# A gated convolution on 32 images: the order of squares, maxima and the last stores

### What is the reference?

```python
x = x + conv_ref(gn(x), w1, b1, wk, bk, b_adap, w_fuse, b_fuse)    # x: 32 x 128 x 96 x 96, float32

def gn(v):         # 32 groups of 4 channels, mean and variance over 4 x 96 x 96
    return (v - mean) / sqrt(var + 1e-5)

def conv_ref(x, w1, b1, wk, bk, b_adap, w_fuse, b_fuse):
    f = relu(conv1x1(x, w1, b1))                                   # 128 -> 32 channels
    pooled = x.reshape(N, C, 3, H // 3, 3, W // 3).max(axis=(3, 5))
    g = relu(conv1x1(pooled, w1, b1))
    W_dyn = wk * g + bk                                            # a 3x3 depthwise filter per image
    y = depthwise_conv3x3(f, W_dyn, padding=1) + b_adap
    return conv1x1(y, w_fuse, b_fuse)                              # 32 -> 128 channels
```

### What was edited?

Three things are moved. On ScalarE the first square of a step comes after s and the second after `fields`, and the total of even steps comes ahead of s. On VectorE each maximum comes one add later, so a half's third maximum is taken in the next step. Of the last three halves, which were stored in three groups each, half 61 is now stored in one transfer.

```diff
--- before.py
+++ after.py
@@ -40,7 +40,7 @@
 
 
 GROUPS = 3
-GROUPED = 3
+GROUPED = 2
 GPIX = CPIX // GROUPS
 
 
@@ -423,14 +423,14 @@
                 if ahead and t % HALVES == 1:
                     total(t + AHEAD - 1)
                 take_f(t)
+                if ahead and t % HALVES == 0:
+                    total(t + AHEAD - 1)
+                take_st(t)
                 if t + AHEAD < STEPS:
                     square(t + AHEAD, 0)
-                take_st(t)
-                if ahead and t % HALVES == 0:
-                    total(t + AHEAD - 1)
+                take_fields(t)
                 if t + AHEAD < STEPS:
                     square(t + AHEAD, 1)
-                take_fields(t)
 
         @block.vector
         def _(dve):
@@ -499,11 +499,13 @@
                 nc.vector.scalar_tensor_tensor(part, c_banks(h, g)[:, :, 0:GPIX], zbias[:], part, ALU.add,
                                                ALU.add).then_inc(c_added, 1)
 
+
             def strips(t, j):
-                if t + AHEAD < STEPS:
-                    strip_maximum(t + AHEAD, j)
-                    if j == 2 and (t + AHEAD) % HALVES == 1:
-                        pool_maxima((t + AHEAD) // HALVES)
+                h, s = (t + AHEAD, j - 1) if j > 0 else (t + AHEAD - 1, 2)
+                if AHEAD < h < STEPS:
+                    strip_maximum(h, s)
+                    if s == 2 and h % HALVES == 1:
+                        pool_maxima(h // HALVES)
 
             take_ref(0)
             for h in range(HALVES):
```

### Where does the old version spend its time?

One profiled execution on the slowest core, in us unless ns is written; L12 is line 12 of the kernel. 1 busy time (PEld: TensorE's weight loads), 2 busy tenths in 40 slices (PEclk: granted clock), 3 DMA queues, 4 the chain that ended last, 5 costly groups with the idle time before them and its releaser, 6 DMA issues.

```text
span 726.7 us, 14467 instructions
## 1 busy us (share of the span) xinstructions
PE 644.5 (89%) x5794; PEld 265.5 (37%) x5794; DVE 684.9 (94%) x582; ACT 575.2 (79%) x702; POOL 573.7 (79%) x421
## 2 busy tenths in 40 slices
PE   1798999999999999999999998899998899999994
PEld 0333333343333334333333333333333333343341
DVE  6799999999999999999999999899899999899955
ACT  5877888888888888888888887788788788688730
POOL 6889888988888898888888977778877788788700
PEclk9999999999999999999999999999999999999998
DMA  9999999999999999999999999999999999999978
GB/s 355 422 422 429 429 425 429 430 422 434 426 431 430 428 431 428 431 429 428 430 431 429 429 425 432 431 430 428 428 430 430 431 427 430 414 417 350 408 311 305
DMA packets 25794, 303.51 MB, mean 418 GB/s; under 512 B 2624, under 2 KB 7552, under 8 KB 8448
## 3 DMA queue, kind: packets, MB, share of 16 engines
q1 hardware_dynamic: 25584, 302.46, 98.5%
q10 hardware_dynamic: 144, 0.13, 0.1%
HBM read 151.59 MB, written 150.99 MB: 416 GB/s over the span
## 4 chain that ended last, share of the span: by engine, by line
DVE 49%; DMA 31%; issue 6%; PE 5%; DVEq 0%; ACT 0%
DVE x_sb L499 28%; DVE strip_max L461 19%; DMA x_sb<-x_in 15%; DMA x_out<-x_sb 15%; PE c_ps L611 2%; PE ab_ps L588 1%; PE ab_ps L599 1%; DVE tapsel L487 1%; PE ab_ps L571 1%; DVE tapw L492 1%; DVE fbias L482 0%; DVE ref L472 0%; DVEq L70 0%; PE c_ps L618 0%; PE c_ps L627 0%
## 5 line engine op out<-in xcount | busy, mean ns | idle before, releaser
L499 DVE SCALAR_TENSOR_TENSOR x_sb<-c_ps,zbias,x_sb 128x1536 f32<-128x1536 f32 x190 | 342.1, 1800 | 10.7 <-PE c_ps L611 10.7
L461 DVE TENSOR_REDUCE strip_max<-x_sb 128x3 f32<-128x1536 f32 x192 | 332.4, 1735 | 0.2 <-DMA x_sb<-x_in 0.2
L306 POOL TENSOR_TENSOR sums<-sums,x_sb 128x1152 f32<-128x1152 f32 x120 | 317.2, 2643 | 13.2 <-POOL sums L306 0.4
L373 ACT ACTIVATE squares<-x_sb,ref 128x2304 bf16<-128x2304 f32 x128 | 282.6, 2208 | 45.5 <-DVE ref L472 26.6
L611 PE MATMUL c_ps<-fields,tapw 32*128 32x384 f32 x1520 | 182.7, 533 | 15.4 <-DVE x_sb L499 11.3
L306 POOL TENSOR_TENSOR sums<-x_sb 128x1152 f32<-128x1152 f32 x60 | 159.7, 2662 | 35.5 <-DMA x_sb<-x_in 35.5
L571 PE MATMUL ab_ps<-x_sb,w_fold 128*32 128x480 f32 (+2 forms) x1536 | 157.6, 536 | 4.1 <-ACT fields L409 1.2
L397 ACT ACTIVATE f_sb<-ab_ps,fbias 128x480 f32<-128x480 f32 (+1 forms) x192 | 119.6, 634 | 50.3 <-PE ab_ps L571 44.8
L588 PE MATMUL ab_ps<-f_sb,stw 128*32 128x392 f32 x1152 | 145.5, 514 | 1.3 <-ACT f_sb L397 1.3
L599 PE MATMUL ab_ps<-s_sb,const_sb 32*128 32x384 f32 x1152 | 137.6, 487 | 1.7 <-ACT s_sb L404 0.6
L611 PEld LDWEIGHTS c_ps<-fields,tapw 32*128 32x128 f32 x1520 | 65.5, 183 | 85.4 <-DVE x_sb L499 79.7
(11 more groups left out here) (52 smaller groups left out, 241.1 us busy)
## 6 DMA issues: line engine op xcount, KB each, us to landing
x_out<-x_sb SPq DMA_DIRECT2D x61, 2304.0 KB, 22.4
x_sb<-x_in SPq DMA_DIRECT2D x50, 2304.0 KB, 27.6
x_sb<-x_in SPq DMA_DIRECT2D x24, 1152.0 KB, 22.3
x_out<-x_sb SPq DMA_DIRECT2D x9, 768.0 KB, 5.5
x_sb<-x_in SPq DMA_DIRECT2D x6, 768.0 KB, 8.7
const_sb<-const_in SPq DMA_DIRECT2D x1, 352.5 KB, 10.6
const_sb<-const_in ACTq DMA_DIRECT2D x1, 128.0 KB, 5.3
w_sb<-w_in SPq DMA_DIRECT2D x1, 64.0 KB, 10.7
```

The costliest lines, as they stand in the source:

```text
L306: nc.gpsimd.tensor_tensor(to, quarter(h, 0) if j == 1 else to, quarter(h, j), ALU.add).then_inc(summed, 1)
L373: nc.scalar.activation(squares[:], half(h)[:, j * QPIX:(j + 1) * QPIX], ACT.Square, bias=ref[:, m % NX:m % NX + 1], scale=-1.0, accum_out= ...
L461: nc.vector.tensor_reduce(strip_max[:, p, :], blocks, AX.XY, ALU.max).then_inc(maxed, 1)
L499: nc.vector.scalar_tensor_tensor(part, c_banks(h, g)[:, :, 0:GPIX], zbias[:], part, ALU.add, ALU.add).then_inc(c_added, 1)
```

### How fast was the old version?

| | us |
|---|---|
| median of 3 runs | 728.55 |
| lowest, highest | 728.47, 728.58 |
| the profiled execution's own time | 728.5 |
| its span in the profile | 726.7 |
| VectorE busy (94% of the span) | 684.9 |
| TensorE matmul busy (89%) | 644.5 |
| ScalarE busy (79%) | 575.2 |
| GpSimd busy (79%) | 573.7 |
| squares on ScalarE, 128 of 2208 ns | 282.6 |
| maxima on VectorE, 192 of 1735 ns | 332.4 |
| adds on VectorE, 190 of 1800 ns | 342.1 |

### What was expected?

The prediction took the DMA as the body's bound at 22.0 us an image, passed after the change by ScalarE's loop at 22.7 to 23.0 us; 1.1 us over some 29 images gave +32 us: 760 us, range 744 to 774.

### What happened to the run time?

Run time stayed within half a per cent, up by 0.17%.

Before the change the kernel takes 728.69 us (median of 13 runs, 728.47 to 729.35), after it 729.97 us (13 runs, 729.54 to 730.93). The ratio is 1.0017, with an interval of 1.0010 to 1.0025: slower by 1.3 us, where +31 us had been forecast.

A forecast was written before the change was run, and what follows sets the result against it.

The forecast's parts named there:

- the loop over ScalarE: Body, `fields` to `fields` on ScalarE: claimed to become the bound at 22.7 to 23.0 us an image, above the DMA's 22.0.
- The forecast's sum: ScalarE's loop: even half 9.49 - 1.20 + 2.40 = 10.7 us, odd half 12.0 us with the total's about 1.3 us.
- The hold of `fields`: ScalarE, each half: the first square between s and `fields` may hold `fields` up by 0.15 us.
- The extra time of an image: Whole run: 1.1 us an image above the kernel's mean of about 21.6 us, over some 29 images, +32 us.
- the forecast's own 22.0 us: Body: DMA time per image, about 22.0 us for the 9.44 MB that an image loads and stores.
- earlier s and `fields`: ScalarE: removing the squares from ahead of s and `fields` wins nothing, as those waits were covered.
- The other side: Missed overlap fits the loop beneath the transfers, and earlier adds let the end drain sooner: 727.0 us; faster given 0.08.
- The maxima one add later: VectorE: order changes, not work; the last maximum falls among the tail's adds, under 1 us lost.
- The whole store: Tail, half 61 stored whole: starts later but moves in longer runs, counted as 0 to 1 us.

### Why was the prediction wrong?

**That the loop over ScalarE becomes the bound, at 22.7 to 23.0 us an image: this step failed.** The forecast took a loop of one half, from `fields` to `fields`, and set the second square (2.40 us) and in odd steps the total (1.3 us) between `fields` and f; that gave 22.7 to 23.0 us an image, and +32 us. The changed kernel takes 21.53 us. This is its pace and not that of the transfers: with a quarter of the traffic removed it was 21.51 to 21.53 us as well. An image did get longer through ScalarE's order, but by 0.34 us, and not because that loop became the bound. The forecast's sum comes to 22.68 us without the 0.15 us a half for `fields`. By the timeline of the changed kernel three of its terms were too large, and the one excess that it measured is a wait for VectorE:

- From the end of `fields` to f it is 2.09 us in the even half (220.98 to 223.07), not 2.40, and 3.24 us in the odd half (209.83 to 213.07), not 3.70: 0.31 and 0.46 us less. Instructions on ScalarE overlap: the square starts at 220.88 while `fields` lasts to 220.98, and the accumulator's read (222.98 to 223.17) begins within the square and lasts into f. The Trainium skill, "ScalarE: Activation LUTs", section "What ACT_TABLE_LOAD costs", says that activations back to back overlap by about 93 ns; the trace agrees, with 0.10 us here.
- From f to s it is 3.96 and 3.97 us, not 4.35: twice 0.38 us less. f takes 1.67 us in its three pieces, where it took 1.97 us when it came right behind conv_a and waited for the banks one by one. The square ahead of it gives TensorE the time to fill all three, so part of the square's cost comes back.
- The hold of `fields` was put at 0.15 us in each half. In the odd half it was about zero (s to `fields` 2.82 us, against 2.81 us in the tail of the kernel before). In the even half s to `fields` took 3.19 us, 0.38 us more, but the square did not cause it: `fields` waited 0.50 us for TensorE's spread, and the conv_c group ahead of that spread had waited 0.34 us for an add on VectorE.

Without that wait the loop comes to 22.68 - 0.31 - 0.46 - 0.76 = 21.15 us, just under the 21.19 us an image of the kernel before; with the 0.38 us it closes to 21.53 us, the measured image, as starts of one instruction must. So by this reading the loop over ScalarE and TensorE is not what sets the pace. VectorE, busy for 199.37 of 200 us before the change and left out of the forecast's loop, still does: with the maxima moved alone it takes 21.26 us an image without waiting, and with ScalarE's order as well it waits 0.24 us in each image for TensorE, which brings the image's statistics and the next conv_c group late, as the total that they need now runs behind the second square. That makes 21.50 of the 21.53 us.

That ScalarE cannot pass f ahead of a square that waits in front of it was sound. The Trainium skill, "PSUM — Partial Sum Buffer", section "Engine vs sequencer instructions", calls ScalarE's queue strictly first in, first out, and the trace agrees: f starts at 223.07, 0.09 us after the square's accumulator read has begun.

**The extra time of an image was multiplied by all images: this failed too.** Against the 21.19 us at which the kernel before ran between its stalls the new pace is 0.34 us longer; over the 25 images up to 632 us that is 8.5 us, and nothing of it is left in the last of them, whose `fbias` (computed on VectorE once in each image) starts at 632.12 us after the change and at 632.57 us before. The transfers release the late halves: the load of half 60 was issued at 617.42 us before and at 617.91 us after. The kernel before had been ahead and spent 12.5 us waiting between 408 and 632 us; the changed kernel, 2.2 us later at its fourth image and slower in each, waited only 1.4 us. With the stores of the lower rows left out, a quarter of the traffic, the same two orders took 715.51 and 726.97 us, 11.5 us apart. The prediction named the transfers as the bound of the body, at 22.0 us an image, and multiplied the rest over 29 images only because it put the new loop above them. At 21.53 us it is below. Two more slips went into that product. Until 408 us the kernel before took 21.19 us an image, less than 22.0: there VectorE set the pace and the transfers only later. And the 1.1 us an image were counted from the kernel's mean of 21.6 us; from the forecast's own 22.0 us it would have been 0.7 us, or about 20 us in all, still far too much.

**That earlier s and `fields` win nothing: held.** No full kernel with the new order on ScalarE was faster. The other side that the forecast named, overlap that it had missed and a loop beneath the transfers, is what came; but the end did not drain sooner, and the time was 729.97 us and not 727.0.

**The maxima one add later cost under 1 us in the tail: held in size, but the account was incomplete.** The last maximum and the reduction behind it now stand between the first and the second add of half 60, and the last interval between two `fbias` (one in each image) grows from 20.40 to 20.93 us with the maxima alone, and to 21.25 us with the whole change. The forecast missed what the maxima do with ScalarE's order. In odd steps VectorE's next work now depends on statistics that come late. With the old place of the maxima, VectorE does the reduction of the image's maxima (L466, 0.17 us) in the meantime; with the new place it stands idle for 0.24 us, and the reduction comes behind the add and on the chain of waits. So the new order on ScalarE alone gave 21.32 us an image, the maxima alone 21.26 us, and both 21.53 us.

**The whole store costs 0 to 1 us: not resolved.** Alone it took 728.65 us against 728.72 us. Without it the changed kernel took 729.64 us, and the whole change beside it 730.35 us, so a share of some tenths is not excluded.

**The main cause of the measured outcome** is that the longer images, 21.53 us, fit beneath the transfers, which took up all of the loss until 632 us; the 1.3 us that are left arise in the stretch after the transfers have stopped binding. VectorE computes `fbias` once in each image; between the one near 632 us and the one near 696 us the kernel takes 64.31 us instead of 62.79 us, 1.5 us more: twice 0.34 us by the slower image, and 0.85 us in the last one. With ScalarE's order alone this stretch took 63.57 us, with the maxima alone 63.44 us, with both 64.30 us; by their medians only kernels with both orders are clearly slower than before (with both orders and the old stores 729.64 us against 728.62 us). Shown are the longer stretch, in three profiles of kernels with both orders, and that the medians need both. The stretch does not pass into the time one for one, as either order alone lengthened it by 0.8 or 0.7 us and raised the median by only 0.2 or 0.3 us. Nor is it shown that nothing else can make the loss: with ScalarE's order and the store, without the maxima, the median was 728.76 us, but four of eleven runs took 729.71 to 730.01 us. How the remaining tenths divide between the last stores and where the transfers let go (631.9 to 633.3 us over the profiles) stays open too.

### What carries over to other kernels?

Before a slower loop is multiplied by its count, find what the loop cannot move: where the transfers are full and the engines stall later in the run, a loss per step is paid from those stalls, and only the steps after the last stall reach the time. Put every engine that is nearly always busy into the loop, as here VectorE. To see the true price of an order, take traffic away from both kernels and compare them there. When instructions move ahead of another one on the same engine, take its duration as it is when its inputs are complete, and the distance between starts, not the sum of the records.

### What did the runs show of the hardware?

The loads of the last halves went out at nearly the same time in all full kernels, whatever the pace of the engines had been: the load of half 60 between 617.42 and 618.05 us for images of 21.19 to 21.32 us, and between 617.91 and 618.67 us for 21.53 us. With the engines' order of before, a quarter less traffic was worth 13.3 us (728.79 to 715.51 us); with the changed order, 3.0 us (729.97 to 726.97 us).
